# Cross-attention start: plain fp32 projections, clears on VectorE, twelve warm-up products

## The chip, the cores and the metric

The kernel runs on the eight cores of one Trainium2 chip, one batch entry on each. The time is the device time of the slowest core in microseconds (us). A core has TensorE (PE, with its weight loads as PEld), VectorE (DVE), ScalarE (ACT), GpSimd (POOL) and SyncE (SP), which issues transfers. The engines run their own instruction streams and meet at semaphores.

## The reference

For each of 8 batch entries, with 512 query rows, 512 context rows, 256 features and 16 heads of 16:

```python
Q = (query @ Wq.T + bq).reshape(B, Sq, 16, 16).transpose(0, 2, 1, 3)
K = (key_value @ Wk.T + bk) ...   # the same shape
V = (key_value @ Wv.T + bv) ...
attn = softmax(einsum('bhqd,bhkd->bhqk', Q, K) / 4)
context = einsum('bhqk,bhkd->bhqd', attn, V)
x = context @ W_o.T + b_o + query
out = (x - mean(x)) / sqrt(var(x) + 1e-5) * gamma + beta
```

Everything is float32.

## The kernel before

*Operands.* x and the context come transposed, 256 features as C = 2 chunks of 128 partitions, 512 columns each. SP loads (L251 to L260) the Q weights of block 0, the two chunks of x, the K weights of block 0, the two chunks of the context, the K and Q weights of block 1, the V weights and the V bias, in this order. Q and K are each projected in two blocks of 128 rows (eight heads): Q0, K0, K1, Q1. Each operand is split into a high part in TensorE's fp32r form and a low part, the rest (`split`, L188). ScalarE makes the high part of four operands before the first projections and of two after them, VectorE the others (`high`) and every low part (`rest`). A projection (`project`, L297) is then six fp32r products, for each chunk high by high, low by high and high by low; V (`project_v`, L311) is the same in four tiles of 128 rows with 256 columns.

*Stacks.* The result of a projection gets its bias and is again split in two: ScalarE makes the high part (`high_part`, L495), which needs `qk_bias` (loaded by Pool's queue, L785) for the first, and VectorE the low part (`rest_part`, L552). For the scores these parts are laid into `q_stack` and `k_stack` by transfers from SBUF to SBUF: for each of four groups of four heads, two terms of each stack by SP (`stack_group`, L233) and one by Pool (L773). The rows in between have to be zero, so Pool clears both stacks first, in eight memsets of 128x1024 (L789, L790), with the ones beside V (`v_ones`, L792) as a ninth after the first two. `stacks_cleared` counts the eight, and a group's transfers wait for its first two, four, six or eight.

*Order on TensorE.* Seven products on a cleared tile (`keep_warm`, L422, on `warm`, which VectorE clears first) come first, then Q0, K0, K1, Q1, three V tiles, and the scores of 32 steps. A step is two heads against 128 context rows; the fourth V tile follows the second step; P·V (`attend`) runs two pieces behind. The first scores wait for the K and Q stacks of group 0 (L334 to L337), the third step for Q1's low part.

*The rest.* ScalarE takes the 32 exponentials (L524), 128x1024 each. VectorE normalises group by group by its transposes, then the output product (`output`, L414), the residual and the layer norm follow for four tiles of 128 rows, and three stores. A second path for large scores is not run with these inputs.

*Order on VectorE at the start* (L714 to L731): clear `warm`; high and low of Q0's weights and of x's first chunk; lows of x's second chunk, K0's weights and the context; high of K1's weights; then the half-parts of Q0, K0, K1, Q1 with the remaining lows between them; V's bias. On ScalarE (L509 to L517): highs of x's second chunk, K0's weights and the context; then Q0's and K0's high parts, the highs of Q1's weights and of V's, and K1's and Q1's high parts.

Of the kernel before, what the change touches and what calls it, by code (L numbers as in the profile page):

```python
# [23 lines left out]
B, S, D, HEADS = 8, 512, 256, 16  # L24
DK = D // HEADS
P = 128
C = D // P
# [18 lines left out]
RING = 3  # L46
V_FIRST = 3
PROBS = 4
WARM_UP = 7
LN_EPS = 1e-5  # L50
SCORE_SCALE = 1.0 / DK ** 0.5

# [15 lines left out]
WEIGHTS = {Q0: W_Q0, K0: W_K0, K1: W_K1, Q1: W_Q1}  # L68


AS_THEY_COME = [(c, w, d) for c in range(C) for w, d in ((0, 0), (1, 0), (0, 1))]
RESTS_LAST = sorted(AS_THEY_COME, key=lambda product: product[1])
PROJECTION = {Q0: AS_THEY_COME, K0: AS_THEY_COME, K1: RESTS_LAST, Q1: RESTS_LAST}
STORES = ((0, 2), (2, 3), (3, 4))
DIVIDED = GROUPS + 1

# [1 line left out]
def cross_attention(nc, x_t, ctx_t, x_rows, w_qk, w_v, w_o, qk_bias_in, v_bias_in, o_bias_in, gamma_in, beta_in,  # L78
                    consts_in, out):
    with ExitStack() as stack:  # L80
        def sb(name, shape, dt=F32):
            return stack.enter_context(nc.sbuf_tensor(name, shape, dt))
# [16 lines left out]


        qk_w = sb("qk_w", [P, 4, C, P])
        qk_w_hi, qk_w_lo = sb("qk_w_hi", [P, 4, C, P], F32R), sb("qk_w_lo", [P, 4, C, P], F32R)
        v_w, v_w_hi, v_w_lo = sb("v_w", [P, C, D]), sb("v_w_hi", [P, C, D], F32R), sb("v_w_lo", [P, C, D], F32R)
        o_w, o_w_hi, o_w_lo = sb("o_w", [P, C, D]), sb("o_w_hi", [P, D], F32R), sb("o_w_lo", [P, D], F32R)
        cT, cT_hi, cT_lo = sb("cT", [P, C, S]), sb("cT_hi", [P, C, S], F32R), sb("cT_lo", [P, C, S], F32R)
        xT, xT_hi, xT_lo = sb("xT", [P, C, S]), sb("xT_hi", [P, C, S], F32R), sb("xT_lo", [P, C, S], F32R)


        k_parts = sb("k_parts", [P, BLOCKS, 2, S], F32R)
# [23 lines left out]
        var = sb("var", [P, T])  # L133
        squares = sb("squares", [P, T, D + 1])
        minus_half = sb("minus_half", [P, 1])
        rstd = sb("rstd", [P, T])
        gained = residual
        result = sb("result", [P, T, D])
# [13 lines left out]
        y_bank = [y[:, 0:D] for y in y_eps]  # L152

        operands = ("w_q0", "x0", "x1", "w_k0", "ctx0", "ctx1", "w_k1", "w_q1", "w_v")
        loaded, high_ready, rest_ready = [[sem(f"{n}_{what}") for n in operands] for what in ("loaded", "high", "rest")]
        o_w_loaded = sem("o_w_loaded")
        qk_bias_loaded, v_bias_loaded, o_bias_loaded = sem("qk_bias_loaded"), sem("v_bias_loaded"), sem("o_bias_loaded")
        gamma_loaded, beta_loaded = sem("gamma_loaded"), sem("beta_loaded")
# [25 lines left out]
            sem("row_copied"), sem("row_used"))  # L184

        out_rows = out.rearrange("(t p) d -> p t d", p=P)

        def split(n):  # L188

            if n in (X0, X1):  # L190
                return [t[:, n - X0] for t in (xT, xT_hi, xT_lo)]
            if n in (CTX0, CTX1):
                return [t[:, n - CTX0] for t in (cT, cT_hi, cT_lo)]
            if n == W_V:
                return [t[:].rearrange("p c d -> p (c d)") for t in (v_w, v_w_hi, v_w_lo)]
            which = {W_Q0: Q0, W_K0: K0, W_K1: K1, W_Q1: Q1}[n]
            return [t[:, which].rearrange("p c d -> p (c d)") for t in (qk_w, qk_w_hi, qk_w_lo)]

        def parts_of(n):

# [85 lines left out]

        @block.tensor
        def _(pe):
            def products(bank, left, right):

                for c in range(C):
                    (l_hi, l_lo), (r_hi, r_lo) = left(c), right(c)
                    yield bank, l_hi, r_hi, c == 0, False
                    yield bank, l_lo, r_hi, False, False
                    yield bank, l_hi, r_lo, False, c == C - 1

            def project(n):  # L297

                weights, data = WEIGHTS[n], X0 if n in (Q0, Q1) else CTX0
                weight_parts, data_parts = (qk_w_hi, qk_w_lo), (xT_hi, xT_lo) if n in (Q0, Q1) else (cT_hi, cT_lo)  # L300
                for i, (c, w, d) in enumerate(PROJECTION[n]):

                    if n in (Q0, K0) and w == 0:
                        pe.wait_ge((high_ready, rest_ready)[d][data + c], 1)
                    if d == 0 and c == 0:
                        pe.wait_ge((high_ready, rest_ready)[w][weights], 1)
                    last = nc.tensor.matmul(qk_bank[n], weight_parts[w][:, n, c], data_parts[d][:, c], start=i == 0,  # L307
                                            stop=i == C * TERMS - 1)
                last.then_inc(projected, 1)

            def project_v(t):  # L311

                bank = pv[:, t // 2, t % 2 * D:(t % 2 + 1) * D]
                rows = slice(t * P, (t + 1) * P)
                if t == 0:
                    pe.wait_ge(high_ready[W_V], 1)
                    pe.wait_ge(rest_ready[W_V], 1)
                for bank, lhs, rhs, start, stop in products(
                        bank, lambda c: (cT_hi[:, c, rows], cT_lo[:, c, rows]),
                        lambda c: (v_w_hi[:, c], v_w_lo[:, c])):  # L320
                    last = nc.tensor.matmul(bank, lhs, rhs, start=start, stop=stop)  # L321
                if t % 2:
                    last.then_inc(v_projected, 1)

# [162 lines left out]

        @block.scalar
        def _(act):
            def high(n):  # L490
                whole, hi, _ = split(n)
                act.wait_ge(loaded[n], 16)
                nc.scalar.copy(hi, whole).then_inc(high_ready[n], 1)  # L493

            def high_part(n):  # L495
                hi, _, bias = parts_of(n)
                if n == Q0:
# [8 lines left out]
                    nc.scalar.activation(squares[:, t], y_eps[t], ACT.Square, scale=D ** -0.5,  # L506
                                         accum_out=var[:, t:t + 1]).then_inc(var_ready, 1)

            for n in (X1, W_K0, CTX0, CTX1):  # L509
                high(n)  # L510
            high_part(Q0)
            high_part(K0)
            high(W_Q1)
            high(W_V)
            high_part(K1)

            high_part(Q1)  # L517
# [21 lines left out]

        @block.vector  # L540
        def _(dve):
            def high(n):
                whole, hi, _ = split(n)
                dve.wait_ge(loaded[n], 16)
                nc.vector.tensor_copy(hi, whole).then_inc(high_ready[n], 1)  # L545

            def rest(n):
                whole, hi, lo = split(n)
                dve.wait_ge(high_ready[n], 1)
                nc.vector.tensor_tensor(lo, whole, hi.bitcast(F32), ALU.subtract).then_inc(rest_ready[n], 1)  # L550

            def rest_part(n):  # L552
                hi, lo, bias = parts_of(n)
                dve.wait_ge(part_high, n + 1)
# [157 lines left out]
                    step(run, t)  # L712

            nc.vector.memset(warm[:], 0.0).then_inc(warm_ready, 1)  # L714
            for n in (W_Q0, X0):
                high(n)
                rest(n)
            for n in (X1, W_K0, CTX0, CTX1):
                rest(n)
            high(W_K1)  # L720
            rest_part(Q0)
            rest(W_K1)
            rest_part(K0)
            rest(W_Q1)
            rest(W_V)
            rest_part(K1)
            rest_part(Q1)
            add_v_bias(0)
# [35 lines left out]
        @block.gpsimd  # L764
        def _(pool):
            def roots(run):

                for t in range(T):
                    pool.wait_ge(var_ready, run * T + t + 1)
                    nc.gpsimd.tensor_tensor(rstd[:, t:t + 1], var[:, t:t + 1], minus_half[:],  # L770
                                            ALU.pow).then_inc(rstd_ready, 1)

            def stack_group(g):  # L773

                b = g // BLOCKS
                pool.wait_ge(stacks_cleared, 2 * g + 2)
                for terms, n, of_q, done in ((Q_BY_POOL, (Q0, Q1)[b], True, q_stacked_pool),
                                             (K_BY_POOL, (K0, K1)[b], False, k_stacked_pool)):
                    if g % BLOCKS == 0:
                        pool.wait_ge(part_high, n + 1)  # L780
                    for t in terms:
                        pool.dma_start(*term(g, t, of_q)).then_inc(done[g], 16)  # L782

            nc.gpsimd.memset(minus_half[:], -0.5).then_inc(power_ready, 1)
            pool.dma_start(qk_bias[:], qk_bias_in).then_inc(qk_bias_loaded, 16)  # L785

            for g in range(GROUPS):
                pairs = slice(g * SLOTS, (g + 1) * SLOTS)
                nc.gpsimd.memset(q_stack[:, pairs].bitcast(F32), 0.0).then_inc(stacks_cleared, 1)  # L789
                nc.gpsimd.memset(k_stack[:, pairs].bitcast(F32), 0.0).then_inc(stacks_cleared, 1)  # L790
                if g == 0:
                    nc.gpsimd.memset(v_ones[:, :, :, DK:2 * DK], 1.0).then_inc(ones_ready, 1)  # L792
            for g in range(GROUPS):
                stack_group(g)
            pool.wait_ge(residual_loaded, 16)
            pool.wait_ge(o_bias_loaded, 16)
            nc.gpsimd.tensor_tensor(residual[:], residual[:], o_bias[:].unsqueeze(1).to_broadcast([P, T, D]),  # L797
                                    ALU.add).then_inc(bias_added, 1)
            pool.wait_ge(power_ready, 1)
            roots(0)  # L800
            pool.wait_ge(bound_known, 1)
            flag = pool.value_load(bounded[0:1, 0:1])
            with pool.If(flag == 0):
                roots(1)
# [56 lines left out]
```

## Time and profile before

| | us |
|---|---|
| three runs | 66.15 median, 66.01 to 66.37 |
| the profiled execution | 66.45 |
| its span on core 0, the slowest | 64.7 |
| spans of the eight cores | 63.5 to 64.7 |
| busy in it: PE, DVE, ACT, POOL | 48.2, 40.5, 38.1, 17.9 |

The span goes from a core's first instruction to its last; the execution's own time has 1.75 us more around it. Busy times overlap, and an engine's idle time costs nothing unless the chain that ended last passes through it. "issue" in a chain is time in which the engine waited for nothing that the profile shows. One fp32 product of the program is two matmul records, one fp32r product is one. The ends of matmuls are modelled; the distance from one start to the next (the pitch) is the surer number where they run back to back.

### The profile page before, as it was taken

What the parts mean: (1) busy time and instruction counts of PE and PEld (TensorE: products, weight loads), DVE (VectorE), ACT (ScalarE), POOL (GpSimd) and SP (SyncE); (2) the same over time, 40 slices, a digit from 0 to 9 for tenths busy, and PEclk for the clock granted to TensorE, in tenths of its full rate; (3) what the DMA queues carried; (4) which work ended last, traced back from release to release, by engine and by line L of the source; (5) the groups of instructions that cost most, each with busy time, mean ns of one, the idle gap of its engine ahead of it and who ended that gap; (6) DMA issues with size and microseconds to landing.
All of it is one profiled execution on the core that took longest, in us unless ns stands there. A gap on an engine that the chain in (4) does not pass through costs nothing.

```text
span 64.7 us, 1172 instructions; the slowest of 8 cores (63.5 to 64.7 us)
## 1 busy us (share of the span) xinstructions
PE 48.2 (74%) x327; PEld 24.9 (39%) x327; DVE 40.5 (63%) x82; ACT 38.1 (59%) x51; POOL 17.9 (28%) x28
## 2 busy tenths in 40 slices
PE   0891000799999777999999999999999989990000
PEld 0320000677878654233333232223455447960000
DVE  2079999994286806930688998888453265697000
ACT  0000198004394049999999999999999980532000
POOL 1999994001254840000004900000000000354000
PEclk9999999999999999999999999999999999999955
DMA  0296996000568899788798540000000000005410
GB/s 0 81 103 216 267 367 262 3 0 0 129 146 224 237 245 275 156 272 196 130 319 245 97 69 0 0 0 0 10 0 0 0 0 10 0 10 165 153 32 10
DMA packets 4572, 7.16 MB, mean 111 GB/s; under 512 B 720, under 2 KB 2256, under 8 KB 4560
## 3 DMA queue, kind: packets, MB, share of 16 engines
q1 hardware_dynamic: 4144, 5.97, 36.0%
q0 software_dynamic: 416, 1.05, 5.5%
q8 instruction: 5, 0.08, 0.6%
q14 instruction: 7, 0.06, 0.5%
HBM read 3.35 MB, written 0.52 MB: 60 GB/s over the span
## 4 chain that ended last, share of the span: by engine, by line
PE 35%; issue 16%; ACT 15%; DVE 14%; DMA 9%; ACTq 1%; POOL 1%; DVEq 0%; POOLq 0%; SPq 0%
ACT probs L524 14%; DVE qk_w_hi L545 11%; PE scores L353 9%; PE pv L371 9%; PE scores L307 8%; DMA k_stack<-k_parts 6%; DMA qk_w<-w_qk 4%; PE scores L411 2%; PE scores L404 2%; DVE k_parts L555 1%; ACT k_parts L500 1%; PE pv L384 1%; POOL rstd L770 1%; PE pv L404 1%; DVE result L706 1%
## 5 line engine op out<-in xcount | busy, mean ns | idle before, releaser
L524 ACT ACTIVATE probs<-scores 128x1024 f32<-128x1024 f32 x32 | 29.4, 1200 | 2.8 <-PE scores L353 2.8
L353 PE MATMUL scores<-q_stack,k_stack 64*128 64x512 f32 (+1 forms) x80 | 14.2, 418 | 1.1 <-DMA k_stack<-k_parts 0.7
L371 PE MATMUL pv<-probs,v_ones 128*32 128x512 f32 x96 | 12.8, 605 | 0.0
L353 PEld LDWEIGHTS scores<-q_stack,k_stack 64*128 64x128 f32 x80 | 7.2, 184 | 13.9 <-issue 13.4
L545 DVE CAST qk_w_hi<-qk_w 128x256 fp32r<-128x256 f32 x2 | 7.3, 3653 | 1.8 <-DMA qk_w<-w_qk 1.8
L770 POOL TENSOR_TENSOR rstd<-var,minus_half 128x1 f32<-128x1 f32 x4 | 2.2, 556 | 19.9 <-ACT squares L506 19.9
L307 PE MATMUL scores<-xT_hi,qk_w_hi 128*128 128x512 f32 x4 | 2.2, 546 | 6.7 <-DVE xT_hi L545 6.7
L493 ACT ACT_TABLE_LOAD x1 | 1.3, 1283 | 7.9 <-DMA xT<-x_t 7.9
L598 DVE STREAM_TRANSPOSE turned<-pv 128x512 f32<-128x512 f32 (+1 forms) x5 | 3.0, 606 | 4.4 <-PE pv L384 3.0
L797 POOL TENSOR_TENSOR residual<-residual,o_bias 128x1024 f32<-128x1024 f32 x1 | 2.4, 2374 | 11.4 <-DMA residual<-x_rows 11.4
L425 PE MATMUL pv<-warm 128*128 128x512 bf16 x7 | 3.1, 627 | 1.9 <-DVE warm L714 1.9
L384 PE MATMUL pv<-probs,v_ones 128*32 128x256 f32 x64 | 4.3, 384 | 0.2 <-ACT probs L524 0.2
L609 DVE TENSOR_TENSOR context<-turned,recip 128x256 f32<-128x256 f32 (+1 forms) x5 | 4.0, 799 | 0.5
L782 POOL DMA_DIRECT2D q_stack<-q_parts x4 | 2.1, 534 | 6.8 <-ACT q_parts L500 6.8
L307 PEld LDWEIGHTS scores<-xT_hi,qk_w_hi 128*128 128x128 f32 x4 | 1.0, 248 | 7.8 <-issue 7.7
L789 POOL MEMSET q_stack<- 128x1024 f32 x4 | 3.9, 970 | 0.0
L790 POOL MEMSET k_stack<- 128x1024 f32 x4 | 3.9, 970 | 0.0
L500 ACT ACTIVATE q_parts<-scores,qk_bias 128x512 fp32r<-128x512 f32 x2 | 1.4, 689 | 4.2 <-PE scores L307 4.2
L371 PEld LDWEIGHTS pv<-probs,v_ones 128*32 128x32 f32 x96 | 1.9, 108 | 2.7 <-issue 2.5
L563 DVE TENSOR_TENSOR v_ones<-pv,v_bias 128x512 f32<-128x512 f32 x2 | 1.4, 692 | 2.4 <-PE pv L321 2.3
L782 POOL DMA_DIRECT2D k_stack<-k_parts x4 | 2.1, 528 | 2.0 <-ACT k_parts L500 2.0
L500 ACT ACTIVATE k_parts<-scores,qk_bias 128x512 fp32r<-128x512 f32 x2 | 1.4, 689 | 1.9 <-PE scores L307 1.9
(91 smaller groups left out, 77.7 us busy)
## 6 DMA issues: line engine op xcount, KB each, us to landing
q_stack<-q_parts SPq DMA_DIRECT2D x8, 128.0 KB, 3.5
k_stack<-k_parts SPq DMA_DIRECT2D x8, 128.0 KB, 3.3
qk_w<-w_qk SPq DMA_DIRECT2D x4, 128.0 KB, 6.1
xT<-x_t SPq DMA_DIRECT2D x2, 256.0 KB, 5.7
cT<-ctx_t SPq DMA_DIRECT2D x2, 256.0 KB, 6.4
q_stack<-q_parts POOLq DMA_DIRECT2D x4, 128.0 KB, 3.6
k_stack<-k_parts POOLq DMA_DIRECT2D x4, 128.0 KB, 4.1
residual<-x_rows SPq DMA_DIRECT2D x1, 512.0 KB, 5.6
```

What stands on the lines that cost most here:

```text
L307: last = nc.tensor.matmul(qk_bank[n], weight_parts[w][:, n, c], data_parts[d][:, c], start=i == 0, stop=i == C * TERMS - 1)
L353: last = nc.tensor.matmul(scores[:, s % RING, bank, col:col + q1 - q0], k_stack[rows_of(head), head // 2, kt * P:(kt + 1) * P], q_stack[ro ...
L371: last = nc.tensor.matmul(pv[LANES * j:LANES * (j + 1), g % 2, :], v_ones[:, kt, GROUP * g + j, :], probs[:, n % PROBS, j, :], start=kt == ...
L384: last = nc.tensor.matmul(context_bank(g, q0, q1)[LANES * j:LANES * (j + 1)], v_ones[:, kt, GROUP * g + j, :], probs[:, n % PROBS, 2 * par ...
L425: nc.tensor.matmul(pv[:, 0, :], warm[:, 0:P], warm[:], start=True, stop=True)
L500: nc.scalar.activation(hi, qk_bank[n], ACT.Identity, bias=bias).then_inc(part_high, 1)
L524: nc.scalar.activation(probs[:, n % PROBS, 2 * part:2 * part + 2, :], scores[:, s % RING], ACT.Exp, scale=SCORE_SCALE).then_inc(probs_read ...
L545: nc.vector.tensor_copy(hi, whole).then_inc(high_ready[n], 1)
L609: nc.vector.tensor_tensor(context[:, b0:b1, r:r + DK], turned[:, b0:b1, 0:DK], recip[:, b0:b1].unsqueeze(2).to_broadcast([P, b1 - b0, DK]) ...
L782: pool.dma_start(*term(g, t, of_q)).then_inc(done[g], 16)
L789: nc.gpsimd.memset(q_stack[:, pairs].bitcast(F32), 0.0).then_inc(stacks_cleared, 1)
L790: nc.gpsimd.memset(k_stack[:, pairs].bitcast(F32), 0.0).then_inc(stacks_cleared, 1)
```

## The change

Five things change together.

- The splits of the operands go, with their tiles and semaphores. A projection multiplies the loaded fp32 tiles as they are, one product for each chunk, and waits for the transfers themselves.
- VectorE clears the stacks, right after `warm` and ahead of its first half-part; Pool keeps the ones beside V.
- ScalarE begins with an exponential of one element, as soon as Pool has written `minus_half`, and has no splits left.
- VectorE loses all `high` and `rest` of operands; the half-parts of the results stay.
- Twelve warm-up products in place of seven.

```diff
-WARM_UP = 7
+WARM_UP = 12
@@ TensorE
             def project(n):
-                weights, data = WEIGHTS[n], X0 if n in (Q0, Q1) else CTX0
-                weight_parts, data_parts = (qk_w_hi, qk_w_lo), (xT_hi, xT_lo) if n in (Q0, Q1) else (cT_hi, cT_lo)
-                for i, (c, w, d) in enumerate(PROJECTION[n]):
...
+                data, landed = (xT, X0) if n in (Q0, Q1) else (cT, CTX0)
+                pe.wait_ge(loaded[WEIGHTS[n]], 16)
                 for c in range(C):
+                    if n in (Q0, K0):
+                        pe.wait_ge(loaded[landed + c], 16)
+                    last = nc.tensor.matmul(qk_bank[n], qk_w[:, n, c], data[:, c], start=c == 0, stop=c == C - 1)
                 last.then_inc(projected, 1)
...
                 if t == 0:
-                    pe.wait_ge(high_ready[W_V], 1)
-                    pe.wait_ge(rest_ready[W_V], 1)
...
+                    pe.wait_ge(loaded[W_V], 16)
+                for c in range(C):
+                    last = nc.tensor.matmul(bank, cT[:, c, t * P:(t + 1) * P], v_w[:, c], start=c == 0, stop=c == C - 1)
@@ ScalarE
-            for n in (X1, W_K0, CTX0, CTX1):
-                high(n)
+
+            act.wait_ge(power_ready, 1)
+            nc.scalar.activation(first_exp[:], minus_half[:], ACT.Exp)
             high_part(Q0)
             high_part(K0)
-            high(W_Q1)
-            high(W_V)
             high_part(K1)
@@ VectorE
             nc.vector.memset(warm[:], 0.0).then_inc(warm_ready, 1)
-            for n in (W_Q0, X0):
-                high(n)
-                rest(n)
-            for n in (X1, W_K0, CTX0, CTX1):
-                rest(n)
-            high(W_K1)
+
+            for g in range(GROUPS):
+                pairs = slice(g * SLOTS, (g + 1) * SLOTS)
+                for stacks in (q_stack, k_stack):
+                    nc.vector.memset(stacks[:, pairs].bitcast(F32), 0.0).then_inc(stacks_cleared, 1)
             rest_part(Q0)
-            rest(W_K1)
             rest_part(K0)
-            rest(W_Q1)
-            rest(W_V)
             rest_part(K1)
@@ Pool
-            for g in range(GROUPS):
-                pairs = slice(g * SLOTS, (g + 1) * SLOTS)
-                nc.gpsimd.memset(q_stack[:, pairs].bitcast(F32), 0.0).then_inc(stacks_cleared, 1)
-                nc.gpsimd.memset(k_stack[:, pairs].bitcast(F32), 0.0).then_inc(stacks_cleared, 1)
-                if g == 0:
-                    nc.gpsimd.memset(v_ones[:, :, :, DK:2 * DK], 1.0).then_inc(ones_ready, 1)
+            nc.gpsimd.memset(v_ones[:, :, :, DK:2 * DK], 1.0).then_inc(ones_ready, 1)
             for g in range(GROUPS):
                 stack_group(g)
```

## Rows read from the trace of the kernel before

**Rows 1.** The page's part 4: shares of the chain that ended last, by line.

```profile
ACT probs L524 14%; DVE qk_w_hi L545 11%; PE scores L353 9%; PE pv L371 9%; PE scores L307 8%; DMA k_stack<-k_parts 6%; DMA qk_w<-w_qk 4%; PE scores L411 2%; PE scores L404 2%; DVE k_parts L555 1%; ACT k_parts L500 1%; PE pv L384 1%; POOL rstd L770 1%; PE pv L404 1%; DVE result L706 1%
```

**Rows 2.** The chain in order of time, core 0: start us, us, what.

```profile
3.56 7.03 DVE qk_w_hi L545
...
11.70 5.47 PE scores L307 x12
...
18.88 3.68 DMA k_stack<-k_parts
...
23.01 0.51 PE scores L353 x2
...
28.03 1.00 PE pv L371 x8
...
54.61 0.43 PE pv L411 x2
...
57.67 0.45 PE scores L411 x2
```

**Rows 3.** Timeline of core 0, start: start us, us, instruction [idle before].

```profile
1.62 0.71 POOL L785 DMA_DIRECT2D qk_bias<-qk_bias_in  x1 [0.46 <-issue]
...
1.87 3.15 PE L425 MATMUL pv<-warm 128*128 128x512 bf16 x7 [1.87 <-DVE warm L714]
...
2.32 0.97 POOL L789 MEMSET q_stack<- 128x1024 f32 x1
...
3.56 7.02 DVE L545 CAST qk_w_hi<-qk_w 128x256 fp32r<-128x256 f32 x1 [1.83 <-DMA qk_w<-w_qk]
...
7.89 1.28 ACT L493 ACT_TABLE_LOAD   x1 [7.89 <-DMA xT<-x_t]
...
9.46 0.97 POOL L790 MEMSET k_stack<- 128x1024 f32 x1
...
14.30 0.28 DVE L545 CAST qk_w_hi<-qk_w 128x256 fp32r<-128x256 f32 x1
```

**Rows 4.** Tiles xT, cT, qk_bias on core 0: issues, and us to landing.

```profile
L231 SPq DMA_DIRECT2D xT<-x_t x2: 417/420/424, 1.5 to 2.0; - x2
...
DMA to landing us min/median/max: 5.6/5.7/5.8
...
L231 SPq DMA_DIRECT2D cT<-ctx_t x2: 432/432/432, 2.9 to 3.4; - x2
...
DMA to landing us min/median/max: 6.3/6.4/6.5
...
DMA to landing us min/median/max: 5.6/5.6/5.6
```

**Rows 5.** Core 6: its span, first scores on its chain, landings of xT and cT.

```profile
core 6 of [0, 1, 2, 3, 4, 5, 6, 7], span 64.5 us
...
22.66 0.51 PE scores L353 x2
...
DMA to landing us min/median/max: 3.1/4.8/6.5
...
DMA to landing us min/median/max: 7.8/7.9/8.0
```

**Rows 6.** Timelines of PE: core 7 (first row), core 5 (the others).

```profile
15.26 0.39 PE L307 MATMUL scores<-cT_lo,qk_w_hi 128*128 128x512 f32 x1
...
17.79 0.40 PE L307 MATMUL scores<-cT_hi,qk_w_hi 128*128 128x512 f32 x1
18.02 0.40 PE L307 MATMUL scores<-cT_lo,qk_w_hi 128*128 128x512 f32 x1
```

**Rows 7.** Windows, core 0: busy PE, PEld, DVE, ACT, POOL, PEclk, DMA share, GB/s.

```profile
60.00:65.00 5.00, 0.00 (x0) 0.00 (x0) 0.00 (x0) 0.00 (x0) 0.00 (x0) 0.66 0.21 57
```

**Rows 8.** Groups by line and form, core 0: busy us, mean ns.

```profile
L550 DVE TENSOR_TENSOR xT_lo<-xT,xT_hi 128x512 fp32r<-128x512 f32 x2 | 1.3, 688 | 0.1
...
L545 DVE CAST xT_hi<-xT 128x512 fp32r<-128x512 f32 x1 | 0.4, 419 | 0.0
```

More of the change, by code:

```diff
@@ L68 @@
 WEIGHTS = {Q0: W_Q0, K0: W_K0, K1: W_K1, Q1: W_Q1}
-AS_THEY_COME = [(c, w, d) for c in range(C) for w, d in ((0, 0), (1, 0), (0, 1))]
-RESTS_LAST = sorted(AS_THEY_COME, key=lambda product: product[1])
-PROJECTION = {Q0: AS_THEY_COME, K0: AS_THEY_COME, K1: RESTS_LAST, Q1: RESTS_LAST}
 STORES = ((0, 2), (2, 3), (3, 4))
@@ L101, in cross_attention @@
         qk_w = sb("qk_w", [P, 4, C, P])
-        qk_w_hi, qk_w_lo = sb("qk_w_hi", [P, 4, C, P], F32R), sb("qk_w_lo", [P, 4, C, P], F32R)
-        v_w, v_w_hi, v_w_lo = sb("v_w", [P, C, D]), sb("v_w_hi", [P, C, D], F32R), sb("v_w_lo", [P, C, D], F32R)
+        v_w = sb("v_w", [P, C, D])
         o_w, o_w_hi, o_w_lo = sb("o_w", [P, C, D]), sb("o_w_hi", [P, D], F32R), sb("o_w_lo", [P, D], F32R)
-        cT, cT_hi, cT_lo = sb("cT", [P, C, S]), sb("cT_hi", [P, C, S], F32R), sb("cT_lo", [P, C, S], F32R)
-        xT, xT_hi, xT_lo = sb("xT", [P, C, S]), sb("xT_hi", [P, C, S], F32R), sb("xT_lo", [P, C, S], F32R)
+        cT, xT = sb("cT", [P, C, S]), sb("xT", [P, C, S])
         k_parts = sb("k_parts", [P, BLOCKS, 2, S], F32R)
@@ L135, in cross_attention @@
         minus_half = sb("minus_half", [P, 1])
+        first_exp = sb("first_exp", [P, 1])
         rstd = sb("rstd", [P, T])
@@ L154, in cross_attention @@
         operands = ("w_q0", "x0", "x1", "w_k0", "ctx0", "ctx1", "w_k1", "w_q1", "w_v")
-        loaded, high_ready, rest_ready = [[sem(f"{n}_{what}") for n in operands] for what in ("loaded", "high", "rest")]
+        loaded = [sem(f"{n}_loaded") for n in operands]
         o_w_loaded = sem("o_w_loaded")
@@ L186, in cross_attention @@
         out_rows = out.rearrange("(t p) d -> p t d", p=P)
[L188 to L197, printed above, removed]
         def parts_of(n):
@@ L288, in _, with project @@
         def _(pe):
-            def products(bank, left, right):
+            def project(n):
+                data, landed = (xT, X0) if n in (Q0, Q1) else (cT, CTX0)
+                pe.wait_ge(loaded[WEIGHTS[n]], 16)
                 for c in range(C):
[L292 to L297, printed above, removed]
-                weights, data = WEIGHTS[n], X0 if n in (Q0, Q1) else CTX0
-                weight_parts, data_parts = (qk_w_hi, qk_w_lo), (xT_hi, xT_lo) if n in (Q0, Q1) else (cT_hi, cT_lo)
-                for i, (c, w, d) in enumerate(PROJECTION[n]):
[L303 to L308, printed above, removed]
+                    if n in (Q0, K0):
+                        pe.wait_ge(loaded[landed + c], 16)
+                    last = nc.tensor.matmul(qk_bank[n], qk_w[:, n, c], data[:, c], start=c == 0, stop=c == C - 1)
                 last.then_inc(projected, 1)
@@ L313, in project_v @@
                 bank = pv[:, t // 2, t % 2 * D:(t % 2 + 1) * D]
-                rows = slice(t * P, (t + 1) * P)
                 if t == 0:
-                    pe.wait_ge(high_ready[W_V], 1)
-                    pe.wait_ge(rest_ready[W_V], 1)
[L318 to L321, printed above, removed]
+                    pe.wait_ge(loaded[W_V], 16)
+                for c in range(C):
+                    last = nc.tensor.matmul(bank, cT[:, c, t * P:(t + 1) * P], v_w[:, c], start=c == 0, stop=c == C - 1)
                 if t % 2:
@@ L489, in _ @@
         def _(act):
[L490 to L493, printed above, removed]
             def high_part(n):
@@ L541, in _ @@
         def _(dve):
[L542 to L550, printed above, removed]
             def rest_part(n):
```

## The prediction, made before the changed kernel ran

> **What bounds the kernel now.** I read the shares of the chain that ended last first, because the engines' totals mix a start without scores and a main loop [rows 1]. The reader is to see there that one cast on VectorE, `qk_w_hi`, holds 11% of the span, nearly as much as all exponentials on the chain. The same chain in order of time says where [rows 2]: the cast stands from 3.56 to 10.59 us, then come the twelve products of Q0 and K0 (11.70 to 17.17), a copy into `k_stack` (18.88 to 22.56) and the first scores at 23.01. So the start takes 23.0 us and all that follows 64.7 - 23.0 = 41.7.
>
> The timeline of the start shows why the cast is long [rows 3]. A cast of the same shape at 14.30 takes 0.28 us; the one at 3.56 takes 7.02 and ends at 10.58, just after Pool's last clearing memset (9.46 + 0.97 = 10.43). Pool clears back to back from 2.32. The cast was not short of data, which released it at 3.5: it makes no progress while Pool writes. The other inputs were in by then on core 0: x whole at 7.89 (ScalarE's wait), the context at 3.4 + 6.5 = 9.9 [rows 4]. PE stood still from about 5.0 to 11.70.
>
> The main loop is touched by no edit, and scores, P·V and exponentials follow each other on the chain there, so I carry its length over whole: 41.7 us, and 64.5 - 22.66 = 41.8 on core 6 [rows 5].
>
> **The change part by part.**
>
> *Splits gone.* Nine operand splits go, the 7.02 us cast with them. A product now waits for its landings only, so the slowest core's data set the start. The second half of the context lands at 9.9 on core 0 and at 3.4 + 8.0 = 11.4 on core 6 [rows 4, 5]. Today the cast hides that difference.
>
> *Plain fp32 products.* No 128x512 fp32 product of this form stands in the trace. The nearest is output_last, fp32 over 256 columns: two records, 0.43 us for both [rows 2]. Then 512 columns cost 0.86 and a projection of two chunks 1.72 at the fast clock, twice that (3.44) at the slow one; a V tile is two such pairs, 0.86. Today's six products are 6 x 0.23 = 1.38 fast [rows 6] or 6 x 0.43 = 2.58 slow. The bounds for one product: below, 0.25 (P·V runs eight 512-column fp32 records in 1.00, [rows 2], but with four 32-column outputs side by side); above, 1.72, the slow clock. I take 0.86, the row of the same 128x128 form.
>
> *The clock.* The seven warm-ups run at 0.43 us for 512 columns, TensorE's 1.2 GHz level (7 in 3.15, [rows 3]), end at 5.02 and a standstill follows. The products of Q0 then begin at 0.43 again and turn to 0.23 (2.4 GHz) at 15.26 on core 7 and 17.79 on core 5, the first and the last of eight: 3.6 and 6.1 us after 11.7 [rows 6]. Twelve warm-ups take 12 x 0.43 = 5.1, to 7.0. The first half of x is in at 1.5 + 3.1 = 4.6 on core 6 and at 7.1 on core 0 [rows 4, 5], so Q0 follows with almost no gap, and a turn 3.6 to 6.1 us after 1.87 comes at 5.5 to 8.0, ahead of any core's K0. Core 6 then has a gap of some 1.2 us before K0; the clock outlasts more than that: the last product of core 0 ends at 58.1, and the mean of 0.66 over 60 to 65 means full clock up to about 61.6 [rows 2, 7]. Five more warm-ups cost nothing, since x is not in whole before 7.8.
>
> *Sum for core 6.* The first context half lands at 2.9 + 7.8 = 10.7. K0 streams from 10.75 to 12.47 (2 x 0.86; the other half is in at 11.4), its result is there 0.16 later (a record's 0.39 busy less its pitch of 0.23, [rows 6]): 12.63. From K0's end to the first scores the chain takes 23.01 - 17.17 = 5.84 [rows 2]: both engines' parts, the copy of 3.68, the waits. That gives 18.47. PE meanwhile has K1, Q1 and three V tiles: 12.47 + 1.72 + 1.72 + 2.58 = 18.49. Two limits end together; where the wait for the splits goes, PE's own queue and the copies are late next. 18.5 + 41.8 = 60.3, and with the 66.45 - 64.7 = 1.75 around the span 62.1 against 66.45. The runs shown have a median of 66.15, 0.3 lower, so 61.8. Core 0 by the same steps has scores at 17.0, time 60.2. The latest landing of eight will not be 11.4 in every run; I take 61.5.
>
> *VectorE clears.* Eight memsets of 128x1024 now stand ahead of VectorE's first half-part (L555). VectorE's price has no row. Below: casts of 256 and 512 columns (0.28, 0.42) extend to 0.70; above: two subtractions of 512, 1.38; Pool's own memset is 0.97 [rows 3, 8]. I take 0.97, the same operation: 1.87 + 7.8 = 9.6 us, bounds 7.5 and 12.9. K0's half is due at 13.4 on core 6, so the chain does not see them; above 1.44 each, eight times the excess would be late. SP's and Pool's first copies need the first two clears only. Pool keeps one memset and is free early. The Trainium skill ("VectorE: DVE Perf Modes", "Zero memsets can be issued as uint32 (trn2)") puts a memset at one cycle per element whatever the type. With that page's 0.96 GHz my estimate is 1.07 each and 10.4 for the end; the time stays the same by it.
>
> *First exponential.* ScalarE's one table load (1.28 at 7.89) moves to about 1.1 us. Today the cast hides it; after the change it could stand ahead of Q0's half, which is not last. Between nothing and +1.3 if a second load came; I take nothing, as one load serves all functions today.
>
> *Rest.* The fourth V tile runs under two exponentials; SP's constants and residual follow the same waits, all earlier. Nothing.
>
> **Rivals.**
>
> *A, the clock turns late on one core.* If the gaps break the run and the turn comes 3.6 to 6.1 us after core 6's first K0 product (14.4 to 16.9), K0 runs slow to 10.75 + 3.44 = 14.2 and scores begin at 20.2 to 21.6: 63.5 to 64.8, middle 64.1. For: seven warm-ups and a gap left the clock slow. Against: that gap was 6.7 us, this one 1.2.
>
> *B, VectorE's clears halt Pool.* [Rows 3] show one of the two halted by the other. If it goes the other way too, `qk_bias`, issued by Pool at 1.62 in 0.71 us and landed 5.6 after that start [rows 4], is issued only behind the clears (7.5 to 8.2) and lands 4.9 later, 13.1. ScalarE's Q0 half waits for it, to 13.8, K0's follows to 14.5 in place of 13.4: 62.9; with clears of 0.97, 65.0; middle 63.9. Against: so far only a cast is seen halted. The Trainium skill ("SBUF — State Buffer", "Who interferes with whom") rules that Pool and VectorE's two-port modes exclude each other for a whole instruction, and names copy, cast and tensor_scalar as able to enter them. The 7.02 against 0.28 us agrees; for a memset of VectorE no run here shows it.
>
> *C, slower.* TensorE stays at 1.2 GHz through all projections. On core 6 the first scores come at 10.75 + 3 x 3.44 + 3 x 1.72 = 26.2: 69.5. It ties with today where scores begin at 22.9, that is with a turn at 19.6, 9 us after K0 began. For: four passes instead of three cost most at the slow clock. Against: the latest turn seen is 6.1 us.
>
> *D, little moves,* 63 to 66: copies late behind the loads, or something not in this trace.
>
> **How the numbers follow.** Forecast 61.5 (59.7 to 62.5): 0.70; B 63.9: 0.08; A 64.1: 0.11; D: 0.06; C 69.5: 0.04; better than 59.7: 0.01. The range goes from core 0's 60.2 less half a us, if every core's data come early, to the near half of A and B: 59.7 to 63.9. A measurement tells 0.5%, 0.33 us, from no change. Slower are C and the far end of D, so 0.93 faster, 0.02 the same, 0.05 slower.
>
> **What would show it.** Right: the first Q0 product within 1.5 us of the last warm-up, K0's records at a pitch of 0.43, scores from 17 to 18.5 core by core in the order of their landings, the clears done by 12.9. Wrong: K0's records at 0.86 (A, C); ScalarE's Q0 half released by `qk_bias` (B); first scores released by a clear or by a copy of over 5 us; more than 41.8 us from the first scores to the end.

## The result and the profile after

The changed kernel took 62.34 us as a median (61.21 to 63.39), against 66.26 for the kernel before on the same chip; the ratio is 0.926 with a 95% interval of 0.9165 to 0.9355. Repeated twice, each time beside fresh runs of the kernel before, it came to 0.9206 [0.9119, 0.9292] and 0.9278 [0.9225, 0.9331]. The medians also hold executions in which some cores kept a lower granted clock to the end or one core fell far behind the rest, and the ratios leave these out: with every execution counted, the medians of the three are 0.941, 0.929 and 0.932 of the kernel before. The profiled execution took 61.57, with spans of 58.1 to 59.7 on the eight cores and core 6 the slowest.

The head of the page of the changed kernel, its busy times, and the shares of the chain that ended last by line:

```profile
span 59.7 us, 1107 instructions; the slowest of 8 cores (58.1 to 59.7 us)
...
PE 49.5 (83%) x316; PEld 22.1 (37%) x316; DVE 35.2 (59%) x78; ACT 35.6 (60%) x46; POOL 10.8 (18%) x20
...
DMA xT<-x_t 14%; PE pv L340 13%; PE scores L322 13%; ACT probs L487 12%; PE scores L281 11%; PE pv L290 4%; PE scores L380 2%; PE scores L373 2%; SPq L216 1%; PE pv L353 1%; POOL rstd L719 1%; PE pv L373 1%; DVE result L659 1%; PE pv L380 1%; ACTq L492 1%
```

The cast that led [rows 1] with 11% is gone from the chain, and the landing of x leads it in its place. PE's busy time hardly moved (48.2 to 49.5), while VectorE lost 5.3 us and Pool 7.1: the gain is a wait, not work of TensorE. The chain of core 6 in order of time, start, us, what:

```profile
1.99 8.08 DMA xT<-x_t
10.20 6.43 PE scores L281 x14
16.63 2.59 PE pv L290 x12
19.22 0.45 PE scores L322 x2
...
55.61 0.48 DVE result L659
```

The reader is to see one unbroken run on TensorE from 10.20 to the first scores, at 19.15: the start is now a landing and TensorE's own queue, where [rows 2] had the cast, the products and a copy into `k_stack`. The timeline of the same core shows the parts (start, us, instruction, idle before it):

```profile
1.25 1.28 ACT L475 ACT_TABLE_LOAD   x1 [1.25 <-POOL minus_half L733]
...
1.88 4.79 PE L394 MATMUL pv<-warm 128*128 128x512 bf16 x12 [1.88 <-DVE warm L667]
...
2.33 0.97 POOL L735 MEMSET v_ones<- 128x1024 f32 x1
...
2.97 0.91 DVE L672 MEMSET k_stack<- 128x1024 f32 x1 [0.16 <-issue]
...
7.99 1.10 PE L281 MATMUL scores<-xT,qk_w 128*128 128x512 f32 x2 [1.32 <-DMA xT<-x_t]
...
9.41 0.91 DVE L672 MEMSET k_stack<- 128x1024 f32 x1 [0.16 <-issue]
...
10.20 1.10 PE L281 MATMUL scores<-xT,qk_w 128*128 128x512 f32 x2 [1.12 <-DMA xT<-x_t]
...
11.24 3.67 PE L281 MATMUL scores<-cT,qk_w 128*128 128x512 f32 x8
11.40 0.69 ACT L464 ACTIVATE q_parts<-scores,qk_bias 128x512 fp32r<-128x512 f32 x1 [8.65 <-PE scores L281]
...
14.75 1.88 PE L281 MATMUL scores<-xT,qk_w 128*128 128x512 f32 x4
```

K0 and K1, eight records, start at 11.24 and Q1 follows at 14.75: 3.51 for four products, 0.88 each. Two waits end together ahead of K0: Q0 frees TensorE at about 11.1 by the pitch of its records, and the first half of the context lands then too (issued at 2.9, 8.2 us to landing). Pool's one memset runs beside VectorE's, and neither waits. The landings of xT and of cT on this core, from their tiles, min, median and max after the issue:

```profile
DMA to landing us min/median/max: 6.3/7.2/8.1
...
DMA to landing us min/median/max: 8.2/8.3/8.3
```

On the other cores the context took 5.4 to 7.2 us, K0 began at 8.4 to 9.9 and the first scores came at 17.0 to 17.8. From the first to the last exponential it is 29.44 us on all eight, before and after alike.

### The profile page after: what moved, and what is told of

It reads as the page before. It is cut to its first block, busy times and chain, and to the rows that moved or that the text cites. A ratio compares the mean times of both kernels' runs of the same rounds, so it can differ in the third digit from the quotient of the medians.

```text
span 59.7 us, 1107 instructions; the slowest of 8 cores (58.1 to 59.7 us)
## 1 busy us (share of the span) xinstructions
PE 49.5 (83%) x316; PEld 22.1 (37%) x316; DVE 35.2 (59%) x78; ACT 35.6 (60%) x46; POOL 10.8 (18%) x20
## 4 chain that ended last, share of the span: by engine, by line
PE 49%; DMA 14%; issue 13%; ACT 12%; SPq 1%; POOL 1%; ACTq 1%; DVE 1%; POOLq 0%; DVEq 0%
DMA xT<-x_t 14%; PE pv L340 13%; PE scores L322 13%; ACT probs L487 12%; PE scores L281 11%; PE pv L290 4%; PE scores L380 2%; PE scores L373 2%; SPq L216 1%; PE pv L353 1%; POOL rstd L719 1%; PE pv L373 1%; DVE result L659 1%; PE pv L380 1%; ACTq L492 1%
## 5 line engine op out<-in xcount | busy, mean ns | idle before, releaser
L394 PE MATMUL pv<-warm 128*128 128x512 bf16 x12 | 4.8, 580 | 1.9 <-DVE warm L667 1.9
L281 PE MATMUL scores<-xT,qk_w 128*128 128x512 f32 x8 | 4.1, 611 | 2.4 <-DMA xT<-x_t 2.4
L672 DVE MEMSET q_stack<- 128x1024 f32 x4 | 3.6, 912 | 0.6 <-issue 0.6
L672 DVE MEMSET k_stack<- 128x1024 f32 x4 | 3.6, 912 | 0.6 <-issue 0.6
L290 PE MATMUL pv<-v_w,cT 128*128 128x256 f32 x16 | 3.9, 386 | 0.0
L281 PE MATMUL scores<-cT,qk_w 128*128 128x512 f32 x8 | 3.7, 601 | 0.0
L290 PEld LDWEIGHTS pv<-v_w,cT 128*128 128x128 f32 x16 | 3.0, 190 | 1.2 <-issue 0.8
L394 PEld LDWEIGHTS pv<-warm 128*128 128x128 bf16 x12 | 1.6, 136 | 4.6 <-issue 4.6
L508 DVE SCALAR_TENSOR_TENSOR q_parts<-scores,qk_bias,q_parts 128x512 fp32r<-128x512 f32 x2 | 1.5, 751 | 2.8 <-ACT q_parts L464 2.8
L281 PEld LDWEIGHTS scores<-xT,qk_w 128*128 128x128 f32 x8 | 1.4, 189 | 4.7 <-issue 4.7
```

The costliest lines, as they stand in the source:

```text
L281: last = nc.tensor.matmul(qk_bank[n], qk_w[:, n, c], data[:, c], start=c == 0, stop=c == C - 1)
L290: last = nc.tensor.matmul(bank, cT[:, c, t * P:(t + 1) * P], v_w[:, c], start=c == 0, stop=c == C - 1)
L394: nc.tensor.matmul(pv[:, 0, :], warm[:, 0:P], warm[:], start=True, stop=True)
L672: nc.vector.memset(stacks[:, pairs].bitcast(F32), 0.0).then_inc(stacks_cleared, 1)
```

## The experiments

A measure that doesn't depend on when the data land is the time from K0's first record to the first scores. Over the eight cores of the changed kernel it is 7.9 to 8.7 us, mean 8.2.

**Control.** The changed kernel unchanged, twice.

> The changed kernel as it is. Theory (the start is set by the landings on the slowest core, the clock has turned before K0): about 61.5, first scores on the last core 18 to 19.5 us, K0's records at a pitch of 0.43 us on all eight cores. Rival (on some core the clock turns late, after K0 began): a core with K0's records at 0.86 and first scores after 20, time 63 to 64.

> The changed kernel as it is, to stand beside the three others of this call on the same chip. Expected: 61.0 to 62.3 us, first scores at 16.6 to 17.8 us on cores whose context lands within 6.5 us of its issue, up to 19.2 where it takes 8.

Measured 61.96 and 61.94 us. K0 ran at the fast pitch on all sixteen cores of the two profiles. First scores stood at 16.7 to 17.7 and at 16.8 to 18.8, the latter in the order in which the context had landed on the cores.

**Where the cast went.** The kernel before, with two of its casts moved from VectorE's list to ScalarE's:

```diff
-            for n in (X1, W_K0, CTX0, CTX1):
+            for n in (W_Q0, X0, X1, W_K0, CTX0, CTX1):
...
             for n in (W_Q0, X0):
-                high(n)
                 rest(n)
```

> The kernel before, with the splits, Pool's clears and seven warm-ups as they were; only the two high parts that VectorE made first (Q0's weights, x's first half) are made by ScalarE. If the cast stood still because Pool wrote: no instruction of 7 us is left, the first product comes at 8 to 9.5 in place of 11.7, K0 ends near 14.2 on the last core, first scores near 20, time about 63.3, so some 3 of the 4.3 us. Rival (splits and their hand-overs are the cost, or VectorE's subtractions stand still beside Pool as well): the first low part still ends near 11 and the time stays above 65.5.

Measured 63.27 us, ratio 0.9493 [0.9427, 0.9559]. The timeline of core 5:

```profile
4.99 0.41 ACT L493 CAST qk_w_hi<-qk_w 128x256 fp32r<-128x256 f32 x1
5.00 0.97 POOL L788 MEMSET q_stack<- 128x1024 f32 x1
...
5.50 0.43 DVE L550 TENSOR_TENSOR qk_w_lo<-qk_w,qk_w_hi 128x256 fp32r<-128x256 f32 x1 [3.78 <-ACT qk_w_hi L493]
```

ScalarE makes the cast in 0.41 us where VectorE took 7.02 [rows 3], with Pool clearing all the while, and VectorE's subtraction (5.50) passes beside a memset of Pool in 0.43. So it is VectorE's cast that stood still beside Pool's memsets, not VectorE as such, and two moved casts bring about 3.4 us, some two thirds of the whole change. No run keeps this cast on VectorE and takes the memsets away; that they are the cause is read from the eight cores of the kernel before. There the cast begins at 3.56 to 4.45, with the landing of the weights, and ends at 10.58 or 10.59 on every core, right behind Pool's last memset (10.43). The latest start is core 2's:

```profile
4.45 6.14 DVE L545 CAST qk_w_hi<-qk_w 128x256 fp32r<-128x256 f32 x1 [2.72 <-DMA qk_w<-w_qk]
```

The Trainium skill ("SBUF — State Buffer", "Who interferes with whom") has a subtraction of two SBUF operands contend only with Pool instructions that read; the 0.43 beside a memset agrees.

**The clears back on Pool**, all else as changed:

```diff
-                    nc.vector.memset(stacks[:, pairs].bitcast(F32), 0.0).then_inc(stacks_cleared, 1)
+                nc.gpsimd.memset(q_stack[:, pairs].bitcast(F32), 0.0).then_inc(stacks_cleared, 1)
+                nc.gpsimd.memset(k_stack[:, pairs].bitcast(F32), 0.0).then_inc(stacks_cleared, 1)
```

> The changed kernel with the clears back on Pool, in their old order; VectorE has nothing before Q0's half-part. With no cast left at the start nothing can stand still beside Pool. Theory (where the clears run is worth nothing once the splits are gone): K0's chain and the median within 0.3 us of the changed kernel (61.9 in the runs before this), Pool done at 10.43, its first copy not before. Rival (the place of the clears is part of the gain): VectorE's half-parts or Pool's copies late by some us, 63 or more.

Six executions took 61.65 to 64.72 us and gave no ratio; the profiled one is the 61.65, with first scores at 16.6 to 18.5. With no cast beside them, the place of the clears shows nothing in that execution, but the changed kernel didn't run beside it, so a small effect stays open. Yet they aren't free on VectorE. The chain of core 4 of the changed kernel, where the data landed earliest, runs through them:

```profile
9.41 0.91 DVE k_stack L672
10.32 0.56 DVE q_parts L508
...
12.21 4.44 DMA k_stack<-k_parts
...
17.11 0.51 PE scores L322 x2
```

VectorE's half of Q0 waits until the last clear ends at 10.32, SP's queue waits for that half, and K's last copy is issued behind it. Core 4 ends 1.6 us before core 6, so the time doesn't see it.

**Seven warm-ups, and sixteen** (in a second kernel).

```diff
-WARM_UP = 12
+WARM_UP = 7
```

> The changed kernel with seven warm-up products in place of twelve. They end at 5.0, 2 to 5 us before the data. If the five more keep the clock from starting slow: Q0 and K0 at 0.86 a record on most cores, K0 1.7 us later, first scores 20 to 21.5, time 63.5 to 64.8 as worked out for a late turn. Rival (the run of projections turns the clock by itself in time, five warm-ups are worth nothing): within 0.3 us of the kernel with twelve.

Measured 63.8 us, without a ratio; the unchanged kernel beside it has 61.96. Q0 ran at least in part at the slow pitch, 0.86 us a record, on six cores, K0 began at that pitch on three, cores 1 and 4 lost nothing, and the first scores came at 16.5 to 20.9. The timeline of PE on core 3, the latest:

```profile
1.88 3.02 PE L394 MATMUL pv<-warm 128*128 128x512 bf16 x7 [1.88 <-DVE warm L667]
6.12 1.10 PE L281 MATMUL scores<-xT,qk_w 128*128 128x512 f32 x2 [1.21 <-DMA xT<-x_t]
9.35 2.05 PE L281 MATMUL scores<-xT,qk_w 128*128 128x512 f32 x2 [2.14 <-DMA xT<-x_t]
11.19 5.44 PE L281 MATMUL scores<-cT,qk_w 128*128 128x512 f32 x8
```

Its windows, with us, busy PE, PEld, DVE, ACT, POOL, then PEclk, DMA share and GB/s:

```profile
10.00:12.00 2.00, 2.00 (x3) 0.65 (x2) 0.33 (x1) 0.50 (x1) 0.00 (x0) 0.50 0.77 285
...
14.00:16.00 2.00, 2.00 (x4) 0.80 (x4) 0.30 (x1) 0.69 (x1) 0.00 (x0) 0.78 0.64 147
```

The granted clock is at half, the 1.2 GHz level, when K0 begins, K0 and K1 take 5.44 us in place of 3.67, and the scores come at 20.87. This is rival A's picture, with seven warm-ups instead of twelve.

> The changed kernel with sixteen warm-up products, 6.8 us at the slow pitch, longer than the longest wait for the turn seen before (6.1 us). If a late turn on some core costs time with twelve: that is gone, time 61.2 to 61.6 in every execution. If the landings alone set the end: the same median as with twelve, as the extra four end before 8.7 and the last core's x is not whole until 10. If they stand in the way of early data: up to 0.7 longer, on no more than the early cores.

Measured 62.17 us, ratio 0.9289 [0.9238, 0.934]: more than twelve bring nothing, against 0.9206 for twelve. In the profiled execution, 64.01 us, the context of core 4 landed late, 8.9 to 9.3 us after its issue. Its timeline of PE, and its windows:

```profile
12.01 5.37 PE L281 MATMUL scores<-cT,qk_w 128*128 128x512 f32 x8 [3.11 <-DMA cT<-ctx_t]
```

```profile
10.00:12.00 2.00, 0.00 (x0) 0.02 (x1) 0.86 (x2) 0.00 (x0) 0.55 (x1) 1.00 0.93 326
12.00:14.00 2.00, 1.99 (x3) 0.97 (x4) 0.00 (x0) 0.00 (x0) 0.00 (x0) 0.54 0.69 202
```

So this gap of 3.11 us behind Q0 cost the clock in spite of the longer warm-up. The scores of this core came at 21.61.

**A bridge over that gap**: five more warm products between Q0 and K0.

```diff
+                if n == Q0:
+                    keep_warm(5)
```

> The changed kernel with five more products on the cleared tile between Q0 and K0 (1.07 us at the fast pitch). In the longer executions seen so far one core waits 2 to 3 us for the context and then runs K0 at the slow pitch. If that loss is what makes them long: executions of 63.5 become rare and the median stays at 61.5 to 62, while a core whose context is early loses up to 1.07 less its gap. If the landing itself makes them long: the same spread, and the median up to 0.6 higher.

Measured 63.74 us, ratio 0.9299 [0.9255, 0.9343], no better than the changed kernel. In its profile the first half of the context landed on every core at most 0.1 us after Q0 was done, so what the bridge is for wasn't tested. Where the context is already there the bridge is in the way, some 1.1 us of it on core 2, where the first half had landed at 8.6. Its timeline of PE:

```profile
8.88 1.24 PE L394 MATMUL pv<-warm 128*128 128x512 bf16 x5
9.96 2.31 PE L281 MATMUL scores<-cT,qk_w 128*128 128x512 f32 x5
```

**The context's landing**: V's weights loaded ahead of it.

```diff
+            load(v_w[:], w_v, loaded[W_V])
             load(cT[:, 0], ctx_t[:, 0], loaded[CTX0])
```

> The changed kernel with V's weights (256 KB) loaded ahead of the context instead of behind it. Theory (the last core's context sets the first scores one to one): context 0.8 to 1.2 us later, K0's records as fast as before or, where the gap grows, at the slow pitch; first scores on the last core 1 us later, time 62.5 to 63.5, up to 64.5 with the clock lost. Rival (PE's queue of K1, Q1 and V or the copies set the first scores, not the landing): within 0.3 us.

The profiled execution took 62.94 us, 1.4 over the changed kernel's; there is no ratio, and the changed kernel didn't run beside it. The first half of the context landed at 8.7 to 11.4, mean 9.8, against 9.1 in the changed kernel's profile. The timelines of PE on core 1 (first row) and core 3 (second), and the windows of core 1:

```profile
10.09 5.37 PE L281 MATMUL scores<-cT,qk_w 128*128 128x512 f32 x8 [2.29 <-DMA cT<-ctx_t]
...
11.51 3.67 PE L281 MATMUL scores<-cT,qk_w 128*128 128x512 f32 x8 [1.67 <-DMA cT<-ctx_t]
```

```profile
10.00:11.00 1.00, 0.92 (x2) 0.48 (x3) 0.86 (x2) 0.00 (x0) 0.00 (x0) 1.00 1.05 347
11.00:12.00 1.00, 1.00 (x3) 0.48 (x2) 0.00 (x0) 0.00 (x0) 0.00 (x0) 0.74 0.28 84
12.00:14.00 2.00, 2.00 (x4) 0.71 (x3) 0.65 (x1) 0.69 (x1) 0.20 (x1) 0.50 0.31 70
```

Both cores reach the scores late, at 19.69 and 19.42: core 1 mostly by the clock, which fell after K0 had begun, core 3 by the landing alone: from K0 to its scores it takes 7.9 us, as on core 6 of the changed kernel.

**Without the first exponential**, run twice:

```diff
-            act.wait_ge(power_ready, 1)
-            nc.scalar.activation(first_exp[:], minus_half[:], ACT.Exp)
```

> The changed kernel without the one-element exponential. The table load (1.28 us) then stands ahead of Q0's half, from Q0's end. Theory: K0's end follows Q0's by 1.8 to 2.5 us, so Q0's half is done about when K0's is due; at most 0.2 us on cores without a gap, nothing on late cores, median within 0.3. Rival (the load is on the path): first scores and time later by 1.3.

Measured 63.94 us, ratio 0.9599 [0.9564, 0.9634]. That spoke against the expected nothing, so it was repeated beside the control:

> The changed kernel without the one-element exponential, a second time. Theory: the table load of 1.28 us moves behind Q0's product, Q0's and K0's high parts come 0.6 us apart instead of 1.9, their copies stand one behind the other on SP's queue, and the first scores come 1.0 to 1.8 us later than in the changed kernel on cores with early data: 62.3 to 63.3 us, about 1 over the unchanged kernel of this call. Rival, the forecast's own term: the exponential is worth nothing, the first look was made on a chip with a low clock on some cores: the same time as the unchanged kernel within 0.3 us, and first scores on the cores at full clock at 16.6 to 17.8.

Measured 63.37 us, ratio 0.9545 [0.9497, 0.9593], against 0.9278 for the unchanged kernel beside it. From K0 to the scores it is now 9.4 to 10.0 us on every core, mean 9.7, 1.5 more than with the exponential. The chain of core 4 in order of time says why:

```profile
8.54 1.28 ACT L464
9.84 0.70 ACT q_parts L464
...
10.64 0.76 DVE q_parts L506
...
11.47 0.53 SPq L227
...
12.10 0.54 SPq L233
...
12.73 4.77 DMA k_stack<-k_parts
...
17.96 0.51 PE scores L322 x2
```

The table load of 1.28 stands ahead of Q0's high part, the low part waits for the high, SP's queue waits for the low part of Q before it issues K's copies, and the copy that the scores wait for then takes 4.77 among its neighbours. TensorE waits 1.4 to 2.0 us for it on every core.

**The copies ahead of the scores.** Pool's copies of group 1 held back until SP's K copies of group 0 are in; then, besides, two V tiles ahead of the scores instead of three:

```diff
+                if g == 1:
+                    pool.wait_ge(k_stacked[0], 16 * len(K_BY_SP))
...
-V_FIRST = 3
+V_FIRST = 2
```

> Pool waits until both K copies of group 0 that SP issues have landed before it issues its own copies of group 1. Theory: on the cores where TensorE waits 0.3 to 0.7 us for the stack of K (five of eight in the changed kernel's profile) the copies of group 0 share the queues with those of group 1; alone they land 0.3 to 0.5 us earlier, first scores at 16.5 to 17.3 on these cores, and 61.0 to 61.6 us. Rival: the copies take what they take alone, first scores and time as in the unchanged kernel within 0.2 us.

Measured 61.49 us, ratio 0.924 [0.92, 0.9281]. The wait for `k_stack` is gone on all eight cores, and K0 to scores is 7.8 to 8.2, mean 7.9. The timeline of PE on core 3:

```profile
14.46 2.75 PE L290 MATMUL pv<-v_w,cT 128*128 128x256 f32 x12
...
17.15 0.73 PE L322 MATMUL scores<-q_stack,k_stack 64*128 64x512 f32 x4
```

The scores follow V at the pitch of TensorE's own queue. The gain that the theory saw is there on these cores, but the slowest core didn't wait for copies in the first place, and the interval overlaps the changed kernel's.

> The same wait of Pool, and two V tiles instead of three ahead of the first scores. Theory: TensorE's queue ahead of the scores is one V tile (0.86 us) shorter, so the three cores that go from V to the scores without a wait gain up to 0.4 us before the copies hold them: 60.8 to 61.4 us. Rival: the copies end at the same time anyway and the V tile only moves into the main loop, where TensorE is short: first scores 0 to 0.4 earlier, the exponentials' stretch 0.4 to 0.9 longer than 29.44, time equal or up to 0.5 us longer than with three tiles.

Measured 61.4 us, ratio 0.923 [0.9188, 0.9272]. TensorE now waits for the copies, on five cores by 0.45 us or more, and on five the scores come 7.3 to 7.6 after K0, but the exponentials' stretch grew from 29.44 to 30.2: the V tile is paid in the main loop, as the rival said. Neither version beats the changed kernel by more than the intervals tell.

## Why the prediction came out, point by point

The forecast was 61.5 us; the profiled execution took 61.57 and the median was 62.34, within the range. Not every step held.

- **What bounds the kernel before** held. A cast that stood still beside Pool's memsets was the cause: with the cast on another engine the time is 63.27 us, and on all eight cores of the kernel before it ends with the last memset, wherever it began.
- **The landing of the slowest core sets the start** held, but that it was core 6 again was luck: in the two repeats cores 5 and 3 ended last, and core 6's context was the first of eight to land. The size was off, by x and by the context alike. x took up to 8.1 us where [rows 5] had 6.5, and Q0 ended only at about 11.1; the first half of the context landed at 11.1, not 10.7. So K0 began at 11.24, not 10.75.
- **An fp32 product at 0.86 us** held: 0.88.
- **Two limits that end together** held. Three cores go from V to the scores without a wait, core 6 among them; the others wait 0.3 to 0.7 us for the copies. Taking either limit away leaves the other.
- **Scores at 18.5 and 41.8 us from there to the end** were two terms off in opposite directions. The scores came at 19.15, 0.65 late. From there core 6 took 40.6. The main loop did carry over (first scores to the end of VectorE's last result: 36.96 us before, 36.94 after); the difference is the last store, the longest of three in each of these rows of `out` on core 6, before and after:

```profile
DMA to landing us min/median/max: 2.6/3.0/4.3
```

```profile
DMA to landing us min/median/max: 2.2/2.3/3.0
```

  It landed 3.0 us after its issue instead of 4.3; the other cores of the changed kernel have 3.5 to 4.0. What shortened it wasn't tested. So 1.3 us of the 4.8 between the two spans of core 6 lie in a store that no edit touches, and the close hit of the forecast is luck: a late start and a quick last store cancel. The store can outweigh the start: in the second repeat core 1 had the last scores, at 18.8, but its last store took 1.7 us; core 3, with scores at 17.9 and a store of 4.1, ended last.
- **The clock turned ahead of K0** on every core: right, and rival A didn't come. By the pitches it turned between about 5.0 (core 4) and 8.0 us (core 0), on four cores within Q0's first record, which took 0.53 to 0.75 there; K0, K1 and Q1 ran fast. But the reason given for the gap, that the clock outlasts over 3 us of standstill and the gap therefore costs nothing, held only in part. After gaps of 1.67 (V's weights early, core 3) and 2.00 (a repeat, core 3), and of 2.42 and 2.44 within Q0 on single cores of the kernel with two V tiles first and of the one with Pool's clears, K0 stayed fast; after 2.29 (V's weights early, core 1) and 3.11 (sixteen warm-ups, core 4) it ran slow. In the three profiles of the changed kernel 23 of 24 cores had no gap over 1.5 us ahead of K0, and the 24th kept the clock over 2.00; a longer gap isn't ruled out.
- **VectorE's clears** took a row of 0.91 at a pitch of 1.07 us and ended at 10.32, inside the bounds and 0.7 later than taken. The Trainium skill ("VectorE: DVE Perf Modes", "Zero memsets can be issued as uint32 (trn2)") led to the estimate of 1.07 and 10.4, and the trace agrees with that better than with the row that was taken. That the chain does not see them is true of core 6 and false of core 4.
- **The first exponential is worth nothing** came out as a term and failed as a reason. The forecast said that a table load ahead of Q0's half would not be last. It would: SP issues Q's copies ahead of K's, so a late Q half is a late K copy. The edit didn't gain against the kernel before, where the cast hid the load, but without it the changed kernel has its first scores about 1.5 us later.
- **Rival B** is refuted: Pool's memset of 0.97 runs from 2.33 to 3.30 across VectorE's. C didn't show in any run. D's late copies cost 0.3 to 0.7 us on five cores, and nothing on the slowest.

## What to carry to other kernels

Where one engine's instruction has a row many times longer than a sister of the same shape, look at what runs on the other engines between its two ends and try moving only that instruction; alone it brought two thirds of this change. When a wait goes, follow each engine's queue in order to the next limit, and ask of each work that the old wait covered (a table load, a set of clears) what queue it now stands ahead of. With a time set by the latest of eight cores, forecast the spread of the landings at both ends of the kernel, first load and last store: here these two were the largest misses of the sum.

## What the runs showed of the hardware

- The granted clock can fall after the products have started again: on core 1 with V's weights early, PE resumed at 10.09, the clock read 1.00 until 11 and 0.50 from 12 to 14. A gap of 2.29 us was followed by this, two of 2.42 and 2.44 were not; what tells them apart stays open.
- PEclk reads 1.00 over the first warm-ups, though they run at a pitch of 0.43 us, against 0.22 once the clock has turned (core 4); there only the pitch tells the level. A window of core 6 of the changed kernel:

```profile
2.00:3.00 1.00, 1.00 (x3) 0.29 (x2) 0.84 (x2) 0.73 (x2) 1.00 (x2) 1.00 0.39 126
```

- Pool's memsets stretched a cast of VectorE across eight of them in a row, but a memset (0.91) and a subtraction (0.43) of VectorE ran beside them at their own time.
- The last store of a core landed 1.7 to 4.3 us after its issue over all profiles here, on different cores each time; no run shows what sets it.
